# The gate of a routed feed-forward block made inside the stage before it, and its rows made by GpSimd

## The edit

In step i of the cross stage (2 to 9) the gate logits of batch i - 2 are made. VectorE takes its statistics after the first maximum and makes its normalised rows after the third; GpSimd does the Newton steps. TensorE turns the two tiles into work bank A one after the other, ScalarE copies each into the same buffer (`cOs`), and the logits go to a free corner of bank 7. In bank A the two turns stand between keys 1, keys 2 and queries 3; keys 3 now go before queries 3. Mean and reciprocal root of every row are kept. The loop over the batches behind the stage is gone; when all logits are there, GpSimd makes the rows for the scatter from X and the kept statistics, 16 tiles, and then scatters as before. The gate weights are loaded at the start of the cross stage.

```diff
-    A = (("x", 0), ("scale", 0), ("turn", 1), ("proj", 1), ("k", 1), ("k", 2), ("q", 3), ("turn", 0), ("proj", 0))
+    A = (("x", 0), ("scale", 0), ("turn", 1), ("proj", 1), ("k", 1), ("r", 0), ("k", 2), ("r", 1), ("q", 3), ("turn", 0),
+         ("proj", 0))
...
# pe_cross
+            def turn_rows(i, t):
+                pe.wait_ge(r["xn_ready"], (i - 2) * TT + (t + 1))
+                done(i, "r", t, pe_turn(pe, fill(i, "r", t), cxn[:, t, :], ident))
+
+            def route_logits(i, t):
+                taken(i, "r", t)
+                if t == 0 and i > 2:
+                    pe.wait_ge(r["logits_ready"], i - 2)
+                c = 8 * (DH0 + 1) + t * NE
+                for k in range(KT_D):
+                    last = pe.matmul(ps[:, 7, c:c + NE], cOs[:, k * P:(k + 1) * P], Wg[:, k, :], start=(k == 0),
+                                     stop=(k == KT_D - 1))
+                last.then_inc(r["first_logits"] if t == 0 else r["logits_full"], 1)
...
                     if ahead and u % 2 == 0:
                         queries(i, u // 2)
+                    if routed and u == 4:
+                        turn_rows(i, 0)
                     if ahead and u % 2 == 1:
                         keys(i, u // 2)
...
                 if behind:
                     values(i, before, 6)
+                if routed:
+                    route_logits(i, 0)
+                    turn_rows(i, 1)
                 if ahead:
+                    keys(i, 3)
                     queries(i, 3)
-                    keys(i, 3)
+                if routed:
+                    route_logits(i, 1)
                 if behind:
                     values(i, before, 7)
                     turn_out(i, 0)
...
# act_cross
+            def rows_turned(i, t):
+                o = full(i, "r", t)
+                if t == 1:
+                    act.wait_ge(r["first_logits"], i - 1)
+                taken("r", t, act.copy(cOs, o))
...
                 if ahead:
-                    for j in (1, 2):
-                        query_high(i, j)
-                        key_high(i, j)
+                    query_high(i, 1)
+                    key_high(i, 1)
+                    query_high(i, 2)
+                if routed:
+                    rows_turned(i, 0)
+                if ahead:
+                    key_high(i, 2)
                 if now:
                     act.copy(TOPH[0:NH0, :], full(i, "top", 0)[0:NH0, 0:T]).then_inc(st.top_high, 1)
+                if routed:
+                    rows_turned(i, 1)
...
# dve_cross
+            def route_stats(b):
+                for t in range(TT):
+                    last = dve.bn_stats(stats[:, t, :], X[:, TT * b + t, :])
+                ch.done(last)
+                for t in range(TT):
+                    last = dve.bn_aggr(rmv[:, TT * b + t, :], stats[:, t, :])
+                ch.done(last)
+                if b > 0:
+                    dve.wait_ge(r["rstd_ready"], b)
+                ch.done(dve.tensor_scalar(rveps, rmv[:, TT * b:TT * (b + 1), 1], LN_EPS, None, ALU.add))
+                dve.tensor_scalar(rrstd[:, TT * b:TT * (b + 1)].bitcast(I32), rveps.bitcast(I32), -0.5, 1597463007.0, ALU.mult,
+                                  ALU.add).then_inc(r["stats_ready"], 1)
+
+            def route_rows(b):
+                dve.wait_ge(r["rstd_ready"], b + 1)
+                for t in range(TT):
+                    n = TT * b + t
+                    dve.tensor_scalar(cxn[:, t, :], X[:, n, :], rmv[:, n, 0:1], rrstd[:, n:n + 1], ALU.subtract, ALU.mult
+                                      ).then_inc(r["xn_ready"], 1)
+
+            def take_logits(b):
+                dve.wait_ge(r["logits_full"], b + 1)
+                c = 8 * (DH0 + 1)
+                dve.tensor_copy(logits[:, TT * b:TT * (b + 1), :],
+                                ps[:, 7, c:c + TT * NE].rearrange("p (t e) -> p t e", t=TT)).then_inc(r["logits_ready"], 1)
...
                 for u in range(8):
                     if now:
                         maxima(i, u)
+                    if routed and u == 0:
+                        route_stats(i - 2)
+                    if routed and u == 2:
+                        route_rows(i - 2)
...
                 if behind:
+                    dve.wait_ge(st.pv_full, i * 4)
+                if routed:
+                    take_logits(i - 2)
+                if behind:
                     normalise(i, 1, 1)
...
# pool_cross: route_newton(b) is ln_newton on the kept statistics
+                if st.has(i, "r") and not st.has(i, "q"):
+                    route_newton(i - 2)
                 if st.has(i, "q"):
                     for j in range(KT_D):
+                        if j == 1 and st.has(i, "r"):
+                            route_newton(i - 2)
...
# dve_route: the loop over the batches is left out
             dve.wait_ge(r["logits_ready"], NB)
             for n in range(NT):
                 last = dve.max(best[:, n, :], logits[:, n, :])
...
# pool_route
-            ln_newton(pool, ch, r_norm, 0)
-
-            def batch(b, nxt):
-                ch.fresh()
-                if nxt is not None:
-                    ln_newton(pool, ch, r_norm, nxt)
-            over_batches(pool, batch)
+            pool.wait_ge(r["logits_ready"], NB)
+            for n in range(NT):
+                last = pool.tensor_scalar(XN[:, n, :], X[:, n, :], rmv[:, n, 0:1], rrstd[:, n:n + 1], ALU.subtract, ALU.mult)
+            ch.done(last)
             pool.wait_ge(r["plan_ready"], 1)
-            pool.wait_ge(r["kept"], NT)
             pool.wait_ge(zero_rows, 16)
...
# act_route and pe_route: their loops over the batches are left out too
```

More of the change, by code:

```diff
@@ L313, in has @@
         first, last = {("turn", 0): (1, NB), ("proj", 0): (1, NB), ("turn", 1): (2, NB + 1), ("proj", 1): (2, NB + 1),
-                       ("values", 0): (1, NB), ("top", 0): (0, NB - 1), ("probs", 0): (0, NB - 1),
+                       ("r", 0): (2, NB + 1), ("r", 1): (2, NB + 1), ("values", 0): (1, NB), ("top", 0): (0, NB - 1), ("probs", 0): (0, NB - 1),
                        ("probs", 1): (1, NB)}.get((kind, n), (-1, NB - 2))
@@ L462, in decoder @@
         cOn, cOs = [rowb[:, 4, :], cst[:, C_MUL:C_MUL + D]], rowb[:, 5, :]
+        keep = sb("route_keep", [P, NT * NE + 3 * NT + TT + TT + KT_D * NE])
+        logits = keep[:, 0:NT * NE].rearrange("p (n e) -> p n e", e=NE)
+        rmv = keep[:, NT * NE:NT * NE + 2 * NT].rearrange("p (n s) -> p n s", s=2)
+        rrstd = keep[:, NT * NE + 2 * NT:NT * NE + 3 * NT]
+        rveps = keep[:, NT * NE + 3 * NT:NT * NE + 3 * NT + TT]
+        rnewton = keep[:, NT * NE + 3 * NT + TT:NT * NE + 3 * NT + 2 * TT]
+        Wg = keep[:, NT * NE + 3 * NT + 2 * TT:].rearrange("p (k e) -> p k e", e=NE)
         stats = small[:, 0:12].rearrange("p (t s) -> p t s", t=TT)
@@ L492, in decoder @@
         blockinv = small[:, 184:200]
+        r = {n: sem(f"route_{n}") for n in (
+            "stats_ready", "rstd_ready", "xn_ready", "first_logits", "logits_full", "logits_ready",
+            "mask_ready", "counts_full", "plan_ready", "gate_in", "gate_exp", "gate_ready", "scattered", "gate_w")}
         causal = Attention("causal", sem, causal=True, items={
@@ L1509, in context_values @@
                 done(i, "v", n, pe_project(pe, o, lambda k: CT[:, k, n * P:(n + 1) * P], lambda k: Wkv[:, k, D:2 * D]))
+            def turn_rows(i, t):
[10 more added lines that the diff above has]
+                last.then_inc(r["first_logits"] if t == 0 else r["logits_full"], 1)
             def step(i, par):
                 now, ahead, behind, late = st.has(i, "top"), st.has(i, "q"), st.has(i, "values"), st.has(i, "probs", 1)
+                routed = st.has(i, "r")
                 before = 1 - par
@@ L1572, in pe_cross @@
             pe.wait_ge(st.ones_ready, 1)
+            pe.wait_ge(r["gate_w"], 16)
             st.over(pe, step)
@@ L1621, in out_turned @@
                 taken("turn", t, act.copy(OTb, blocks(full(i, "turn", t))))
+            def rows_turned(i, t):
[3 more added lines that the diff above has]
+                taken("r", t, act.copy(cOs, o))
             def step(i, par):
-                now, ahead, late = st.has(i, "top"), st.has(i, "q"), st.has(i, "probs", 1)
+                now, ahead, late, routed = st.has(i, "top"), st.has(i, "q"), st.has(i, "probs", 1), st.has(i, "r")
                 if late:
@@ L1750, in context_values @@
                                                 rowb[:, BV, :].rearrange("p (h d) -> p h d", h=NH0), ALU.add))
+            def route_stats(b):
[21 more added lines that the diff above has]
+                                ps[:, 7, c:c + TT * NE].rearrange("p (t e) -> p t e", t=TT)).then_inc(r["logits_ready"], 1)
             def step(i, par):
-                now, ahead, behind = st.has(i, "top"), st.has(i, "q"), st.has(i, "values")
+                now, ahead, behind, routed = st.has(i, "top"), st.has(i, "q"), st.has(i, "values"), st.has(i, "r")
```

(25 more changed lines are left out.)

## The computation

```python
x = x + _L1_xattn_ref(_layernorm(x, axis=-1), ctx_2048, ...)
x = x + _L1_ffn_ref(_layernorm(x, axis=-1), gate_w, w0, w1, wo, ...)

def _routed_moe(x, gate_w, w0, w1, wo):
    logits = jnp.einsum('td,de->te', x, gate_w)          # 512 -> 8
    top_logits, top_idx = jax.lax.top_k(logits, 2)
    top_w = jax.nn.softmax(top_logits, axis=-1)
    cw = zeros.at[arange(T)[:, None], top_idx].add(top_w)
    for e in range(8):
        h = silu(x @ w0[e]) * (x @ w1[e])
        out = out + cw[:, e:e + 1] * (h @ wo[e])
```

## Where the time went without the edit

| | before |
|---|---|
| time, median of 3 runs | 2541.82 us (2539.43 to 2546.17) |
| the profiled execution, its own time | 2547.9 us |
| its span in the trace | 2546.1 us |
| PE busy, share of the span | 2160.5 us, 85% |
| DVE busy | 1833.0 us, 72% |
| ACT busy | 1213.1 us, 48% |
| POOL busy | 355.0 us, 14% |
| one maximum over a score tile (L1682, DVE) | 1.22 us, 64 of them |

### Its profile

One profiled execution on the slowest core, in us unless ns is written; L12 is line 12 of the kernel. 1 busy time (PEld: TensorE's weight loads), 2 busy tenths in 40 slices (PEclk: granted clock), 3 DMA queues, 4 the chain that ended last, 5 costly groups with the idle time before them and its releaser, 6 DMA issues.

```text
span 2546.1 us, 35031 instructions
## 1 busy us (share of the span) xinstructions
PE 2160.5 (85%) x11128; PEld 1690.7 (66%) x11128; DVE 1833.0 (72%) x3020; ACT 1213.1 (48%) x2231; POOL 355.0 (14%) x746
## 2 busy tenths in 40 slices
PE   4998898882659999999489999962799999999991
PEld 3666666651327788877358787852588888888881
DVE  4688888888764666656347766442699999999994
ACT  2455444440534344442222333220688888888880
POOL 1022211112441110000212111025000000000005
PEclk9999999985789999999889999655899999999996
DMA  5000000000600000000243333042114133123006
GB/s 212 1 1 9 8 8 8 8 9 9 260 0 13 15 16 12 14 16 13 40 92 88 83 78 91 1 198 111 46 60 195 33 128 128 59 102 128 29 21 206
DMA packets 84548, 162.18 MB, mean 64 GB/s; under 512 B 33712, under 2 KB 58544, under 8 KB 80368
## 3 DMA queue, kind: packets, MB, share of 16 engines
q1 hardware_dynamic: 65600, 113.66, 14.0%
q0 software_dynamic: 7632, 27.00, 3.0%
q10 hardware_dynamic: 11232, 20.45, 2.4%
HBM read 96.59 MB, written 33.03 MB: 51 GB/s over the span
## 4 chain that ended last, share of the span: by engine, by line
PE 64%; DVE 19%; POOL 6%; issue 6%; ACT 3%; DMA 1%; SPq 1%; DVEq 0%; PEld 0%; ACTq 0%; POOLq 0%; PEldq 0%
PE ps L670 18%; PE ps L2384 8%; PE ps L2386 8%; PE ps L2385 8%; PE ps L1127 4%; PE ps L1446 3%; PE ps L1149 2%; DVE scr L887 2%; DVE small L520 2%; DVE small L1682 1%; PE ps L2379 1%; PE ps L1458 1%; POOL sorted_rows L2241 1%; PE ps L747 1%; PE ps L1138 1%
## 5 line engine op out<-in xcount | busy, mean ns | idle before, releaser
L2506 DVE TENSOR_TENSOR ring<-W,ring 128x1024 fp32r<-128x1024 f32 x390 | 456.3, 1220 | 37.7 <-ACT ring_last L2462 21.6
L2462 ACT CAST ring<-W 128x1024 fp32r x390 | 398.2, 1053 | 121.2 <-PE ps L2386 112.6
L670 PE MATMUL ps<-scr,W 128*128 128x256 f32 (+1 forms) x1408 | 338.1, 385 | 12.4 <-DVEq L1744 4.3
L670 PEld LDWEIGHTS ps<-scr,W 128*128 128x128 f32 (+1 forms) x1408 | 252.7, 189 | 60.8 <-issue 10.2
L670 PE MATMUL ps<-W,scr 128*128 128x512 f32 x512 | 253.6, 641 | 17.8 <-DVE scr L951 9.3
L2384 PE MATMUL ps<-ring,rows_turned 128*128 128x512 f32 x546 | 216.8, 397 | 6.4 <-DVE ring L2506 6.4
L2386 PE MATMUL ps<-ring,rows_turned 128*128 128x512 f32 x546 | 213.6, 391 | 0.0
L2385 PE MATMUL ps<-ring,rows_turned 128*128 128x512 f32 x546 | 213.5, 391 | 0.0
L834 ACT ACTIVATE scr<-scr,small 128x128 f32<-128x128 f32 (+1 forms) x256 | 113.3, 443 | 186.6 <-DVE small L893 186.6
L670 PEld LDWEIGHTS ps<-W,scr 128*128 128x128 f32 x512 | 99.9, 205 | 131.7 <-issue 104.3
L1223 ACT COPY scr<-ps 128x512 f32<-128x512 f32 x64 | 37.5, 586 | 219.6 <-PE ps L1138 219.6
(11 more groups left out here) (286 smaller groups left out, 4518.1 us busy)
## 6 DMA issues: line engine op xcount, KB each, us to landing
W<-in_w SPq DMA_DIRECT2D x16, 2048.0 KB, 12.4
W<-in_wo SPq DMA_DIRECT2D x8, 2048.0 KB, 17.2
sorted_rows<-scr POOLq DMA_DIRECT2D x1, 9984.0 KB, 43.2
rowb<-sorted_rows ACTq DMA_DIRECT2D x39, 256.0 KB, 2.7
expert_rows<-scr ACTq DMA_DIRECT2D x39, 256.0 KB, 2.0
query_rows<-q_high SPq DMA_DIRECT2D x64, 128.0 KB, 3.0
key_rows<-k_high SPq DMA_DIRECT2D x64, 128.0 KB, 3.2
W<-in_w_qkv SPq DMA_DIRECT2D x2, 3072.0 KB, 12.5
```

What stands on the lines that cost most here:

```text
L670: last = pe.matmul(o, w(k), x(k), start=(k == 0), stop=(k == KT_D - 1))
L2462: act.copy(ring[slot][:, 0, :], chunk_of_weights(off[c >= UPS], c)).then_inc(ex["chunk_high"], 1)
L2506: dve.tensor_tensor(ring[slot][:, 1, :], chunk_of_weights(off[c >= UPS], c), ring[slot][:, 0, :].bitcast(F32), ALU.subtract).then_inc(ex[" ...
```

## On the chip

Slower: a run takes 0.86% more time than it did.

| | before | after |
|---|---|---|
| time, median of 10 runs each | 2542.19 us (2538.12 to 2547.97) | 2561.22 us (2552.07 to 2582.08) |
| ratio, 95% interval | | 1.0086 (1.0053 to 1.0118) |
| the profiled execution, its own time | 2547.9 us | 2556.91 us |
| its span | 2546.1 us | 2555.0 us |

Slower by 0.86%, or 19 us; 2529 was forecast. The profiled execution of the change is one of its shorter ones. The longer executions ran at a lower mean clock: 2552.07 us at 0.910, 2582.08 us at 0.897. The profiled execution of the kernel before lies at the long end of that kernel's range. So the two traces differ by only 8.9 us, and they are read first.

A forecast was written before the change was run, and what follows sets the result against it. TensorE was taken to bound the cross stage, one dependent chain at half clock the gate loop after it. -46 + 25 + 6 + 3 = -12 us, rounded to -13 for overlapping stalls, gave 2529 us, range 2514 to 2546.

The forecast's parts named there:

- The loop goes, one batch's chain stays: Gate loop behind the cross stage: its 58.8 us chain shrinks to one batch's, estimated 13 us, so 46 us less.
- GpSimd's sixteen tiles: Before the scatter: GpSimd's row tiles at 0.6 to 1.2 us each, beside the 11.1 us plan, delay it 3 us.
- The cross steps: Steps 2 to 7: TensorE's transposes and logit matmuls add 16 us; with 1.5 us per step for VectorE, 25 us.
- Step 8 pays 6 us: Cross stage, step 8, where the clock is low: the change costs about 6 us there.
- The way to end slower: Cross steps and scatter: each step stalls TensorE 4 us more than allowed, GpSimd needs 20 us: about 2556 us.
- Its third part: Cross steps: transposes hold a work bank through ScalarE, with VectorE's maxima-loop work stalling TensorE 4 us more per step than allowed.

## Looking back

### Why the prediction was wrong

It forecast 2529 us, 13 us faster; the kernel became 19 us slower (2561.22 against 2542.19 us, ratio 1.0086). The main cause is double. GpSimd needs 33 us for the rows that the scatter waits for. And VectorE's new work stands among its maxima over the scores, each of which frees a bank that TensorE waits for: scores waited 9.6 us for them in five steps, 1.4 before, and TensorE's granted clock fell. With the same VectorE work moved ahead of the maxima the ratio was 1.0030; with that and the rows made by ScalarE it was 0.9915. In the traced pair the sum came to +8.9 us where -12 had been added up: the rows make 19.5 of these 21 us, steps 2 to 7 of the cross attention 6.8, and its step 8 takes 6.6 off.

- **The loop goes, one batch's chain stays: 46 us less.** Right. The chain took 14.0 us where 59.4 had been, a gain of 45.4.
- **GpSimd's sixteen tiles: 10 to 19 us, 3 of delay.** This step failed most clearly. The price was put between a fill (0.52 us) and an add of two tiles (1.27 us). Measured is 2.08 us, more than the add, for a subtraction and a multiplication with a value per partition each: 33.1 us in all, and the scatter started 22.5 us later after the logits, not 3. With ScalarE making the rows in 11.4 us it started 21.6 us sooner, and the median fell from 2570.72 to 2551.59 us on the same chip. The Trainium skill, "GPSIMD Engine Reference", section 4.1 "Engine selection", calls one-input elementwise work on GpSimd roughly line-rate. The trace differs for this operation, which reads one tile and two values per partition: VectorE made such a tile in 0.54 us before, and the measurement decides.
- **The cross steps: TensorE pays 2.7 us each for its matmuls, VectorE's work 1.5 us.** The sum came near (25 us forecast, 31.8 measured over steps 2 to 7 of the traced execution), but by luck: the split was wrong, and with it the view of what bounds the stage. With VectorE's and GpSimd's part left out, TensorE's work cost 1.2 us in each of the two steps that had the full clock in this trace and before, because half of it fell into idle time; in step 7, which was charged the same 2.7, it cost 5.8 us at a clock of 0.68. VectorE's work was charged 1.5 us, with 27 us that it had left over 80, an average over a step; it took 3.3 us, and in the maxima loop, where every score bank waits for VectorE, it had no such slack. With VectorE's work alone, TensorE doing what it did before, steps 2 to 6 of the one trace, a long execution, were 3.6 to 10.5 us longer at a granted clock of 0.79 to 0.90. The parts do not add up: the median fell by 43 us without VectorE's part and by 33 us without TensorE's, so how the loss divides between the two is not shown.
- **The clock was left out.** The forecast charged stalls at their length. A stall of 1.68 us was followed by the same four matmuls at 1.20 us in place of 0.74. The Trainium skill, "TensorE: Matmul & The Clock Gate", "What's actually happening", says that the array's clock is set by how busy it has been lately; the traces agree in direction, with 0.93 to 1.00 in steps 2 to 6 of the kernel before and 0.87 to 0.96 in those of the change, where the scores waited 9.6 us in place of 1.4. These stalls are not all of it: without VectorE's part no score waited for a maximum, and two of the steps still had 0.96. The clock also bears on the median: executions of the change ran from 2552 us at a mean clock of 0.910 to 2582 at 0.897. The traced one lies 4 us below the median of the change, that of the kernel before 6 us above its own, so the medians are 19 us apart where the traced pair shows 9.
- **Step 8 pays 6 us.** It took 0.6 us less, by luck: its clock was 0.67 in place of 0.55. With VectorE's part left out and TensorE's kept it took 8 us more than before, at 0.50.
- **The way to end slower** that the prediction named had both parts, maxima loop and GpSimd at 20 us, with a price of 2556 us. It was in the right place, though GpSimd took 33 us and the traced steps 6.8 us more than forecast in place of some 24, so that the price came near by luck. Its third part, a work bank that the turned rows hold until ScalarE has copied them, does not show: TensorE's waits for ScalarE were 2.3 us in steps 2 to 6, as before. The chance of ending slower, 0.11, was too low.

What stays open is why executions of one kernel fall to different mean clocks: with VectorE's work moved they still spread over 22 us, with ScalarE making the rows besides the four runs lie within 2.5 us, but four are few, and no trace of a long execution of the change was taken. The traces narrow it down: behind equal stalls the low clock lasts for different times. Step 3 of the change has the stalls of step 5 (0.59 us and 1.67 or 1.68) and took 53.48 us at 0.87, step 5 48.59 at 0.96. In step 6 scores waited 1.5 us in the change and 1.6 us in the kernel with ScalarE's rows, which has the same cross stage; it took 47.85 us at 0.96 in the one and 50.94 at 0.90 in the other.

### What to carry to other kernels

Slack is a property of a place: an engine that is two thirds busy over a step (VectorE, 52.73 of 80 us) can have none in the loop that frees another engine's buffers, so price moved work against the stretch between two releases. Where TensorE's clock falls behind such a stall, as here, the cost is the stall and the slow matmuls behind it. Take the price of an operation on GpSimd from a row of that very operation, and check what it holds up once a loop that overlapped it is gone.

### What the runs showed of the hardware

GpSimd took 2.08 us for a 128x512 fp32 tile with two per-partition scalars, 1.29 us for an add of two such tiles; ScalarE made the same rows, as a scale and a shift, in 0.71 us each (11.38 for sixteen). While GpSimd made the rows, some of VectorE's operations that plan the slots of the rows took longer, others not. Two of them in the change:

```profile
1719.60 1.19 DVE L2207 MAX8 scr<-route_keep 128x8 f32<-128x8 f32 x16
...
1723.89 1.02 DVE L2216 TENSOR_TENSOR scr<-scr,cst 128x128 f32<-128x128 f32 x2
```

and before, where GpSimd was idle:

```profile
1735.68 1.19 DVE L2149 MAX8 scr<-scr 128x8 f32<-128x8 f32 x16
...
1739.52 0.49 DVE L2158 TENSOR_TENSOR scr<-scr,cst 128x128 f32<-128x128 f32 x2
```

The Trainium skill, "GPSIMD Engine Reference", section 8 "Key points", names contention of the two engines where VectorE reads two SBUF inputs; these rows agree, with 1.02 us against 0.49 for that kind and 1.19 against 1.19 for one input. The rest of the plan is mixed: a cast of one 128x32 input took 0.62 us against 0.17, and some operations with two inputs took 0.29 in both. With ScalarE making the rows the 1.02 us were 0.49 again, so GpSimd's work is what lengthened it. It cost the plan 1.9 us here, all hidden behind the rows.
